# Second layer's attention: the order of two turnings on TensorE and of a maximum and a norming on VectorE

**Profiler page.** The page is one execution under the profiler, slowest core; times in us unless marked ns, Lnnn a source line. Parts: engine busy times, 40 slices in busy tenths (PEclk is TensorE's granted clock), DMA queues, the critical chain, the costliest instruction groups (busy, mean ns, idle before and its releaser), DMA issues. The chain is left out here.

```text
span 2267.5 us, 43824 instructions
## 1 busy us (share of the span) xinstructions
PE 2103.3 (93%) x14554; PEld 1770.4 (78%) x14554; DVE 1818.3 (80%) x3860; ACT 1353.7 (60%) x3406; POOL 1273.8 (56%) x1973
## 2 busy tenths in 40 slices
PE   5989999899999998999998999999899999679998
PEld 2358888789988887999997788888788888346666
DVE  5885687688999999888888677778687887688997
ACT  2223454588888887888885433333454555687775
POOL 4923344288899999888886111110344444655444
PEclk9999999999999999999999999999999999899999
DMA  4211021310000020000001300001000000002010
GB/s 139 86 40 75 38 89 56 112 54 15 15 15 17 20 93 15 18 15 20 18 6 32 105 25 26 22 22 58 14 6 9 8 6 1 1 6 69 29 37 20
DMA packets 39934, 82.41 MB, mean 36 GB/s; under 512 B 6048, under 2 KB 25824, under 8 KB 35776
## 3 DMA queue, kind: packets, MB, share of 16 engines
q1 hardware_dynamic: 39712, 79.60, 10.5%
HBM read 67.00 MB, written 12.58 MB: 35 GB/s over the span
## 5 line engine op out<-in xcount | busy, mean ns | idle before, releaser
L1619 PE MATMUL bank<-l_wr,l_xq 128*128 128x256 f32 (+1 forms) x1024 | 210.9, 348 | 2.2 <-ACT l_raw L1727 1.3
L1004 PE MATMUL bank<-m_xr,m_wgr 128*128 128x512 f32 x864 | 209.8, 391 | 0.0
L1727 ACT COPY l_raw<-bank 128x512 f32<-128x512 f32 x256 | 137.8, 592 | 81.9 <-PE bank L1625 47.7
L1004 PEld LDWEIGHTS bank<-m_xr,m_wgr 128*128 128x128 f32 x864 | 157.6, 188 | 30.0 <-issue 0.2
L1943 POOL TENSOR_TENSOR l_tiny<-l_tiny,l_minus_half 128x6 f32<-128x6 f32 x128 | 170.2, 1330 | 10.6
L1619 PEld LDWEIGHTS bank<-l_wr,l_xq 128*128 128x128 f32 x1024 | 156.5, 189 | 19.4 <-issue 2.7
L922 POOL TENSOR_TENSOR m_wgr<-m_wg,m_wgr 128x512 fp32r<-128x512 f32 x18 | 23.4, 1298 | 260.9 <-ACT m_wgr L911 260.9
L1656 PE MATMUL bank<-l_wpr,l_cat 128*128 128x256 f32 x1024 | 166.1, 305 | 0.2 <-POOL l_cat L1993 0.2
L1993 POOL TENSOR_TENSOR l_cat<-l_yo,l_eo 128x512 fp32r<-128x512 bf16 x128 | 153.6, 1200 | 17.9 <-DVE l_yo L1361 15.0
L2324 POOL TENSOR_TENSOR l_pr<-l_pr,l_rowsum 128x512 f32<-128x512 f32 x64 | 67.4, 1053 | 151.7 <-DVE l_rowsum L2292 151.7
L1333 POOL TENSOR_SCALAR l_stage<-l_stage,l_means,l_full_scale 128x128 f32<-128x128 f32 x80 | 71.6, 908 | 141.5 <-DVE l_means L1320 141.5
(11 more groups left out here) (403 smaller groups left out, 6332.7 us busy)
## 6 DMA issues: line engine op xcount, KB each, us to landing
l_stage<-in_l_w SPq DMA_DIRECT2D x8, 1024.0 KB, 4.8
l_xs<-l_saved SPq DMA_DIRECT2D x25, 256.0 KB, 2.6
l_centred<-l_stage SPq DMA_DIRECT2D x6, 1024.0 KB, 4.1
l_stage<-l_centred SPq DMA_DIRECT2D x6, 1024.0 KB, 4.9
m_unsplit<-in_m_w SPq DMA_DIRECT2D x14, 384.0 KB, 3.3
m_wg<-in_m_gu SPq DMA_DIRECT2D x18, 256.0 KB, 2.6
x_norm<-in_ctxT_b SPq DMA_DIRECT2D x32, 128.0 KB, 2.0
l_stage<-in_l_wp SPq DMA_DIRECT2D x4, 1024.0 KB, 4.9
```

The lines of the kernel that those rows point to most:

```text
L1004: r = e.matmul(banks[2 * (n % 2) + half][:, :], WGR[:, u % 2, a, k, half, :], XR[:, b, k, cols], start=k == 0 and m == 0, stop=k == KT - 1 ...
L1619: r = e.matmul(to, XQ[:, q % 2, v, k, :], WR[:, j, part, k, h0 * P:h1 * P], start=k == 0 and part == 0, stop=k == KT - 1 and part == 1)
L1727: r = e.copy(tok(RAW[:, n % 6, 4 * m:4 * m + 4, :]), bank[:, :])
```

**Starting point.**

- median of 3 runs: 2273.58 us (2271.14 to 2276.3)
- profiled execution, its own time: 2269.32 us
- its span in the profile: 2267.5 us
- TensorE matmuls busy: 2103.3 us, 93%
- VectorE busy: 1818.3 us, 80%
- ScalarE busy: 1353.7 us, 60%
- GpSimd busy: 1273.8 us, 56%

**Reference program.**

```python
def _L1_xattn_ref(hidden_states, cond, ...):
    ln_out = _ln(hidden_states, ln_w, ln_b)
    q = _ln(_fp8_linear_pertensor(ln_out, wq, ...).reshape(b, s, g, hpg, d), qln_w, qln_b)
    k = _ln(_fp8_linear_pertensor(ln_out, wk, ...).reshape(b, s, g, d), kln_w, kln_b)
    v = _fp8_linear_pertensor(ln_out, wv, ...).reshape(b, s, g, d)
    core = _gqa(q, k, v).reshape(b, s, nh * d)        # softmax(q k^T * scale) v
    qx = _ln(_fp8_linear_pertensor(ln_out, wqx, ...).reshape(b, s, g, hpg, d), qxln_w, qxln_b)
    kx, vx = jnp.split(jnp.einsum('bsi,oi->bso', cond, w_kv_x), 2, axis=-1)
    kx = _ln(kx.reshape(b, sc, g, d), kxln_w, kxln_b)
    xout = _gqa(qx, kx, vx.reshape(b, sc, g, d)).reshape(b, s, nh * d)
    catq = _div_clamp_fp8(jnp.concatenate([core, xout], axis=-1), proj_smooth)
    return jnp.einsum('bsi,oi->bso', catq, wproj) * (proj_in_scale * proj_w_scale)
```

**Patch.** On TensorE `turn_probs` of piece `s - 17` is listed ahead of `turn_heads` of piece `s - 15`. On VectorE `norm` of piece `s - 15` is listed ahead of `maximum` of piece `s - 16`. No instruction is added, taken away or changed, and each keeps its waits.

```diff
@@ tensor(e), end of a step
                     if N - 2 <= s - 20 < N:
                         warm(e, pt0, 5 if s - 20 < N - 1 else 17)
+                    if 0 <= s - 17 < N:
+                        turn_probs(e, s - 17)
                     if 0 <= s - 15 < N:
                         turn_heads(e, s - 15, s // J - AHEAD + 1 if s % J == 2 and AHEAD <= s // J < B else 0)
-                    if 0 <= s - 17 < N:
-                        turn_probs(e, s - 17)
@@ vector(e)
                     if out:
                         round_out(e, s - 19, 0)
+                    if 0 <= s - 15 < N:
+                        norm(e, s - 15)
                     if 0 <= s - 16 < N:
                         maximum(e, s - 16)
-                    if 0 <= s - 15 < N:
-                        norm(e, s - 15)
                     if 0 <= n < N and n % J == J - 1 and n >= N // 2:
```

**Effect.** The kernel needs nearly the same time, 0.36% more.

| | before | after |
|---|---|---|
| median of 8 runs | 2272.20 us (2269.11 to 2276.30) | 2279.87 us (2275.51 to 2286.29) |
| after over before | | 1.0036, 95% interval 1.0027 to 1.0046 |
| profiled execution, its own time | 2269.32 us | 2286.29 us |
| VectorE busy in it | 1818.3 us | 1870.7 us |
| GpSimd busy in it | 1273.8 us | 1306.0 us |

The kernel became slower by 7.7 us. The profiled execution of after is the longest of its eight: the two profiled spans differ by 17.0 us, the medians by 7.7.

A forecast was written before the change was run, and what follows sets the result against it. TensorE was taken to set the pace; of its 12.9 us wait for the norming about 9 us would go and new waits take back 3, net about 6 us: 2267.5 us, range 2258 to 2279.

The forecast's parts named there:

- TensorE as the bound: Middle of the second layer's attention: TensorE busy all 200.00 us from 1000 to 1200 us, so only its idle time can be won.
- TensorE's wait for the norming: Turning of the heads, 470 to 1200 us: 12.9 us of waiting over 20 steps, of which about 9 us goes.
- all new waits: Steps where VectorE is late already or ScalarE is full: new waits take back an estimated 3 us.
- ScalarE's slack for the later heads: ScalarE gets the heads 0.6 us later; its waits for the projections, some 0.74 us each, give about that much slack.
- The heads' late copies: Copies end after the next step's scores start; TensorE waits 0.15 us in 128 steps, about 2285 us; slower overall 0.16.
- The maximum in time: VectorE's maximum starts about 0.5 us later, done near 938.75, still in time for ScalarE's exponentials at 938.83.
- the norming was priced at 0.95 us in its new place: VectorE, one steady step: norming starts about 1.1 us earlier, done near 938.05; a whole norming counted as 0.95 us.

**Why the prediction was wrong.**

It forecast a gain of about 6 us, and the kernel lost 7.7 us (1.0036, interval 1.0027 to 1.0046), past the end of the range too. Stretches are given by the pieces of the pipeline, from ScalarE's squaring of one piece to its squaring of another. The main cause: in its new place on VectorE the norming, and with it two steps of the rounding near it, stand still while GpSimd's division and other instructions run, and in pieces 28 to 56, where VectorE had little room, that fills VectorE and makes the steps longer, 175.33 to 181.72 us.

**TensorE as the bound: right where it was read, carried over to where it wasn't.** The reason given was that TensorE is busy for all of 1000 to 1200 us. In such a stretch the change did gain: 296.28 to 295.20 us for pieces 77 to 127. But in pieces 28 to 56 VectorE also rounds the next batches' input, and before the change it was busy for 164.29 of 175.33 us there, with 11.0 us to spare. The prediction had that stretch within its sum, but not as one with another limit.

**TensorE's wait for the norming went, but not by the way that was given.** It was to go because the norming starts earlier. It fell from 12.9 to 1.2 us, more than the 9 us forecast; but with the norming moved alone it stayed, at 14.2 us, and with the turnings swapped alone it fell to 0.8 us. So turning the probabilities first took it away, which the prediction named only as more room for the norming; the norming's earlier place alone did not. And this had a price that the sum did not hold: TensorE now waits 12.6 us for GpSimd's division of the probabilities, against a forecast of 3 us for all new waits. With the turnings swapped alone the kernel took 1.0002 of before (0.9994 to 1.0011): won and given back.

**ScalarE's slack for the later heads: right.** With the turnings swapped alone ScalarE's waits for the projections fell from 76.0 to 37.2 us while its waits for the turned heads grew from 12.6 to 56.1 us, and the time stayed. The heads' late copies, named as the way to a slower kernel (19.2 us, at 0.15 us in each of 128 steps), are not the cause: TensorE's waits for them from 470 to 1200 us came to 0.9 us in the changed kernel.

**The maximum in time: wrong.** The maximum, moved behind the norming, was to end just before ScalarE's exponentials want it. ScalarE waited 45.3 us for it, in 80 waits, against 0.5 us in one before. With GpSimd dividing only a quarter of the probabilities it was 10.1 us in 14 waits, so most of this lateness goes with the division that the norming ahead of it meets.

**The step that failed: the norming was priced at 0.95 us in its new place.** The forecast that it would start and be done about 1.1 us earlier took its duration from where it stood before. In the new place it comes next to a clipping (the first step of the rounding to fp8) and at the time of GpSimd's division, and the two engines shut each other out: a norming that starts early in the division stands until it is over (1.79 us instead of 0.95). In the changed kernel 34 of 128 normings start in a division and take over 1.1 us, 12 before. The norming's mean went from 1.038 to 1.268 us, 29.5 us more over the 128 pieces, and that of the clipping ahead of it from 0.419 to 0.605 us, 23.8 us more. Much of this lies where VectorE has room. In pieces 28 to 56 it fills VectorE: the norming took 8.1 us more there, the clipping 3.9 and the masking out of the exponent, a later step of the rounding, 5.7, VectorE is busy for 179.79 of 181.72 us, and the stretch grew by 6.4 us.

**What shows it.** With the norming moved alone the kernel took 1.0033 (1.0021 to 1.0045) and the same stretch 181.42 us, the whole loss. With GpSimd dividing only a quarter of the probabilities, the loss was gone: the new order took 2256.46 us and the old 2261.60, and 166.36 against 167.53 us in the stretch. By the medians that is 5.1 us won, with intervals that overlap; that it lies near the forecast is no support for the forecast, since the shorter division also cut TensorE's new wait for it to 2.8 us. With the other three quarters filled with a constant, which keeps GpSimd at work without reading, the stretch took 170.13 us.

The Trainium skill, "SBUF — State Buffer", section "Who interferes with whom", says that VectorE and GpSimd share a pair of ports under an exclusive lock, that a VectorE instruction with two inputs in SBUF contends with a GpSimd instruction that reads SBUF, and that one with at most one SBUF input outside the two-port modes does not. The traces agree: the norming, with two inputs, waits the division out (1.79 against 0.95 us), the clipping, a `tensor_scalar` of bf16, which the page of the Trainium skill counts among the forms that can enter a two-port mode, is held as well (0.73 against 0.28 us), and the maximum, from PSUM, takes 0.68 to 0.69 us in the 12 cases that start inside a division. By that rule the old order was the better one: in the steps shown it put the instruction that can't be held at the time of the division. It did so only in part, since in pieces 28 to 56 its norming took 1.18 us in the mean.

**What stays open.** In pieces 56 to 77 the changed kernel lost another 4.3 us. Most of it is VectorE's part too: with the norming moved alone this stretch lost 3.7 us (142.07 against 138.41), with the turnings swapped alone 0.6. The norming's mean rose there from 1.18 to 1.48 us; four normings stood beside GpSimd's splitting of the output weights (3.12 to 3.14 us each; before, three of 2.13 to 2.52), three beside a division. The mean granted clock of the stretch was 0.98 in the changed kernel, 0.99 in both of these runs and 1.00 before, so nearly all of it lay at the higher of the clock's two levels (2.4 GHz); what the rest cost was not separated. How far a fill of GpSimd's, which reads nothing, would hold a norming was not seen either.

**What to carry to other kernels.**

The order of instructions on VectorE is also an arrangement beside GpSimd: before an instruction is moved, look at what GpSimd runs at its new time, and where there is a choice, leave an instruction that reads PSUM, or a reduction, beside GpSimd's long ones, as none of these was held here (0.68 us for the maximum, 0.94 us for the sum of squares). A wait that is shown as idle time may be a harmless place for the other engine's work; filling it can turn visible idle time into standing time that the profile books as busy. And read the limit in every kind of step, not in the longest stretch alone: the stretch with the least room sets the price.

**What was not expected of the hardware.**

- The standing shows as a longer instruction, on either side: GpSimd's `tensor_scalar` of 128x6 (L1941), 0.20 us alone, had a mean of 0.80 us after and 0.33 us before, VectorE's norming 1.27 and 1.04 us. The list of waits holds none of it.
- No reduction was held in these traces: the sums of squares read SBUF, and those that start inside a division take 0.94 us, before and after.
- A fill, which reads nothing, still held VectorE's clipping, a `tensor_scalar` of bf16: 9 of the 11 that started during one stood until 0.15 us after its end, up to 0.54 instead of 0.28 us.
- Undisturbed, a fill of 128x384 f32 on GpSimd took 0.42 us, a division of 128x128 0.40 us, one of 128x512 1.04 us.
